# The heads of two cross-attention layers, made inside the self-attention layers before them

### What does this kernel compute?

```python
def L0X(x, cond):                      # cond: the context; 16 heads of 16
    q = heads(x @ Wq + bq)
    k, v = split(cond @ Wkv + bkv)     # all 8 * 64 context rows are keys of every token
    q, k = fq_sym(q, per row and head), fq_sym(k, per row and head)    # 8-bit levels
    v = fq_sym(v, per feature over all rows)
    a = fq_unsigned(softmax(q @ k.T * scale))
    return merge(a @ v) @ Wp + bp

def L2X(query, kv):                    # linear attention, per sequence
    k, v = split(kv @ Wkv.T)
    q, k = phi(query @ Wq.T), phi(k)   # phi(t) = t + 1 where t > 0, else exp(t)
    summary, ksum = k.T @ v, k.sum(0)  # per head; needs the context only
    return (q @ summary / (q @ ksum + eps) * sigmoid(query @ Wg.T + bg)) @ Wo.T
```

### What does the change do?

A helper object is made before the self-attention. Its tiles lie behind the cross-attention's weights in `weights_b`, so they live across both layers, and its own semaphores do too; they are cleared in a block of their own after both.

For L0: the context's keys and values are projected in slots 1 and 3 of L0A, their quantisation is spread over later slots of VectorE, ScalarE and GpSimd, and the first sequence of L0X is turned, projected and quantised in the last nine slots of L0A, where there are no more scores. The key quantisation takes two row tiles at a time. L0X begins with its slots. For L2: the context projection goes into L2A's first block, the feature map into two places of its pipeline, the eight sums into its last block, whose two output projections are also reordered around the squares. L2X loses its first block. All loads of weights are started in the same places as before, that of the next layer at the start of L0X's and L2X's first remaining block.

```diff
+class CrossHead(Apart):
+    def pe_keys(self, pe, m):                        # 2 calls, 4 matmuls 128x256 each
+        if m == 0:
+            pe.wait_ge(self.loaded, 16)
+        for j in range(2):
+            t = 2 * m + j
+            last = project(pe, c.bank(4 + m)[:, j * DM:(j + 1) * DM], lambda k: ctxT[:, k, t * P:(t + 1) * P],
+                           lambda k: w["wk"][:, k, :])
+        last.then_inc(self.k_made, 1)
...
 # L0A, TensorE's slots
+                    if s == 1:
+                        for m in range(2):
+                            H.pe_keys(pe, m)
+                        H.pe_values(pe, 0)
+                    if s == 3:
+                        H.pe_values(pe, 1)
+                        pe.wait_ge(H.k_taken, 2)
+                    if s == 5:
+                        pe.wait_ge(H.vT_ready, KC)
...
+                    if s == U + 1:
+                        pe.wait_ge(exp_ready, U)
+                        for t in range(H.KT):
+                            H.pe_turn_keys(pe, t)
+                    if s == U + 3:
+                        pe.wait_ge(first_ready, U)
+                        pe.wait_ge(second_ready, U)
+                        for m in range(2):
+                            H.pe_turn_values(pe, m)
...
+                    if s >= U + PAIRS - 1:
+                        H.pe_turn_queries(pe, s - (U + PAIRS - 1))
 # L0A, VectorE's slots
+                    for m in range(2):
+                        for piece in range(3):
+                            if s == KEYS_AT + 6 * m + 2 * piece:
+                                H.vec_quantise_keys(v, m, piece)
+                    if s in (VALUES_AT, VALUES_AT + 2):
+                        H.vec_value_scale(v, (s - VALUES_AT) // 2)
...
 # L0X, TensorE
                 pe.wait_ge(S.loaded, 16)
-                for t in range(KT):
-                    project(pe, c.bank(t)[:, 0:DM], lambda k: ctxT[:, k, t * P:(t + 1) * P],
-                            lambda k: w["wk"][:, k, :]).then_inc(k_made, 1)
-                for f in range(KC):
-                    project(pe, c.bank(4 + f), lambda k: w["wv"][:, k, f * P:(f + 1) * P],
-                            lambda k: ctxT[:, k, :]).then_inc(v_made, 1)
...
                 for s in SLOTS:
+class ContextSums(Apart):
+    def vec_min(self, v):                            # VectorE, L2A's step 15
+        v.eng.wait_ge(self.kv_taken, SEQS)
+        v(v.eng.tensor_scalar(flat(self.km), flat(self.kk), 0.0, None, ALU.min), self.k_min, free=True)
...
 # L2A, first block: TensorE, ScalarE; then the pipeline; then the last block
                 for j in range(TT):
                     pe_qk(pe, j)
+                K.pe_project(pe)                     # 32 matmuls 128x256
                 pe_v(pe)
...
                 S.act_xT(a)
+                K.act_take(a)
...
+                    if u == 16:
+                        K.act_exp(a)
...
-                for j in range(TT):
-                    pe_y(pe, j)
+                pe_y(pe, 0)
                 pe_squares(pe)
+                pe_y(pe, 1).then_inc(yo_made, 1)
+                K.pe_sum(pe)
...
-                S.vec_norm_of(v, SEQS)
+                S.vec_norm_stats(v)
+                for s_ in range(5):
+                    K.vec_sum(v, s_)
+                S.vec_norm_scale(v, SEQS)
+                for s_ in range(5, SEQS):
+                    K.vec_sum(v, s_)
+def attention_and_cross(attn, shared, rest):
+    def run(core, n, prefetch, prefetch_cross, *prefetch_ffn):
+        with shared(core, n + 1) as K:
+            attn(core, n, prefetch, K)
+            rest(core, n + 1, prefetch_cross, *prefetch_ffn, K)
+            K.clear()
+    return run
```

More of the change, by code:

```diff
@@ L365, in turn_probs, with __init__, place @@
     return pe.transpose(out[:, 2 * P:3 * P], p[:, 2 * P:3 * P], ident)
-def sublayer_l0_attn(core, n, prefetch):
+class Apart(Sublayer):
+    def __init__(self, core, n, tag, at):
+        self.core, self.nc = core, core.nc
+        self.ctx = ExitStack()
+        self.sems = []
+        self.tag = tag
+        self.w = Views(core.region[n % 2], BLOBS[n][1])
+        self.loaded = core.loaded[n]
+        self.tail = core.region[n % 2][:, at:]
+        self.used = 0
+    def place(self, shape, dt=F32):
+        n_ = columns(shape) // (1 if dt is F32 else 2)
+        ap = self.tail[:, self.used:self.used + n_]
+        self.used += n_
+        if dt is not F32:
+            ap = ap.bitcast(dt)
+        if len(shape) == 2:
+            ap = ap.rearrange("p (a b) -> p a b", a=shape[0])
+        if len(shape) == 3:
+            ap = ap.rearrange("p (a b c) -> p a b c", a=shape[0], b=shape[1])
+        return ap
@@ L379, in sublayer_l0_attn @@
         i = s // PAIRS + ahead
+        if (what, i) in (("X", SEQS), ("Q", SEQS)):
+            continue
         if 0 <= i < SEQS:
@@ L418, in pe_side @@
                 pe.wait_ge(side_vec, vec_through(steps[m - 1]))
-            if what == "X":
+            if what in ("X", "HX"):
                 if i == 1:
                     pe.wait_ge(c.x_rest, 32)
+                at = TT if what == "HX" else (i + 1) * TT
+                if what == "HX":
+                    pe.wait_ge(row_ready, 1)
                 for k in range(KC):
                     for j in range(TT):
-                        last = pe.transpose(halves[:, k, j * P:(j + 1) * P], c.X[:, (i + 1) * TT + j, k * P:(k + 1) * P], c.k["ident"])
+                        last = pe.transpose(halves[:, k, j * P:(j + 1) * P], c.X[:, at + j, k * P:(k + 1) * P], c.k["ident"])
+            elif what == "HQ":
+                for j in range(TT):
+                    last = project(pe, halves[:, j, :], lambda k: c.XT[:, k, j * P:(j + 1) * P], lambda k: H.w["wq"][:, k, :])
             elif what in ("Q", "K"):
@@ L468, in vec_side @@
             e.wait_ge(side_made, number[x] + 1)
-            if what == "Q":
+            if what == "HQ":
+                v(e.tensor_tensor(H.row, halves, over(H.w["bq"], TT), ALU.add), side_vec)
+            elif what == "Q":
                 for ch in range(KC):
@@ L618, in _ @@
                         S.vec_norm_scale(v, i + 1, i)
+                        if i == 0:
+                            eng.sem_inc(row_ready, 1)
+                    for m in range(2):
+                        for piece in range(3):
[3 more added lines that the diff above has]
+                        H.vec_value_scale(v, (s - VALUES_AT) // 2)
+                    if s in (VALUES_AT + 4, VALUES_AT + 6):
+                        H.vec_output_weights(v, (s - VALUES_AT - 4) // 2)
+                    if s in (U + 1, U + 2):
+                        H.vec_query_scales(v, s - U - 1)
+                    if s == U + 3:
+                        for m in range(2):
+                            H.vec_values(v, m)
             @block.gpsimd
             def _(g):
+                p = Counted(g, H.pool_step)
+                p(g.memset(H.kparts, 0.0), free=True)
+                p(g.memset(H.rq, 0.0))
                 g.wait_ge(S.loaded, 16)
                 for i in range(SEQS):
+                    if i in (4, 5):
+                        H.pool_parts(p, i - 4)
                     if i:
@@ L667, in sublayer_l0_cross @@
             i = s // PAIRS + ahead
-            if 0 <= i < SEQS and (what, i) not in steps:
+            if 0 <= i < SEQS and (what, i) != ("T1", 0):
                 step_at[s] = (what, i)
@@ L778, in vec_side @@
                     e.wait_ge(q_parts, TT * i)
[L779 removed]
+                v(e.tensor_tensor(row, halves, over(w["bq"], TT), ALU.add), side_vec)
             else:
@@ L852, in scores @@
                     b, j, m = place(p)
[L853 to L856, removed]
+                    if m == 0 and b:
                         pe.wait_ge(side_act, act_through((("T0", "T1")[j], b)))
@@ L1265, in sublayer_l0_ffn, with __init__, pe_project, act_take @@
         S.clear()
+class ContextSums(Apart):
+    def __init__(self, core, n):
+        super().__init__(core, n, "L2Xk", width(BLOBS[n][1]) + 3 * F1024)
+        self.CW = P + HEADS // KC
+        self.kk, self.km, self.ke, self.ks = (self.place((SEQS // 2, DM)) for _ in range(4))
+        self.vv = self.place((SEQS // 2, KC, self.CW))
+        self.KVall = self.place((SEQS, KC, self.CW))
+        self.kv_made, self.kv_taken, self.k_min, self.k_exp, self.k_ready, self.sum_made, self.sum_ready, self.v_filled = self.sem(
+            "kv_made", "kv_taken", "k_min", "k_exp", "k_ready", "sum_made", "sum_ready", "v_filled")
+        self.banks = (3, 4, 5, 7)
+        self.sum_banks = (1, 2, 3, 4)
+    def pe_project(self, pe):
+        c, w = self.core, self.w
+        pe.wait_ge(self.loaded, 16)
+        for m in range(SEQS // 2):
+            bank = c.bank(self.banks[m])
+            ctx = lambda k: c.k["cT"][:, k, 2 * m:2 * m + 2, :].rearrange("p s m -> p (s m)")
+            project(pe, bank[:, 0:DM], ctx, lambda k: w["wk"][:, k, :])
```

(46 more changed lines are left out.)

324 lines of the change are left out of this document (174 added, 150 removed).

### Where does the old version spend its time?

One profiled execution on the slowest core, in us unless ns is written; L12 is line 12 of the kernel. 1 busy time (PEld: TensorE's weight loads), 2 busy tenths in 40 slices (PEclk: granted clock), 3 DMA queues, 4 the chain that ended last, 5 costly groups with the idle time before them and its releaser, 6 DMA issues. The chain is left out here.

```text
span 3391.5 us, 55655 instructions
## 1 busy us (share of the span) xinstructions
PE 2930.5 (86%) x17032; PEld 2162.0 (64%) x17052; DVE 2438.6 (72%) x7578; ACT 1913.3 (56%) x5799; POOL 688.9 (20%) x1048
## 2 busy tenths in 40 slices
PE   8986774969999999984689867699999999999676
PEld 5763443847777778762267653477777777778555
DVE  5666775458888888677856587667767767767687
ACT  4655885226655565655612237566666666666343
POOL 0004441111111111125422113211111111111132
PEclk9996665989999999996599899799999999999688
DMA  1004776000000000101100104100000000000012
GB/s 67 2 1 96 133 132 162 1 16 1 1 1 1 1 1 1 47 1 54 32 19 2 52 31 128 25 1 1 1 1 1 1 1 1 1 1 1 39 23 52
DMA packets 192549, 96.27 MB, mean 28 GB/s; under 512 B 186240, under 2 KB 190464, under 8 KB 190592
## 3 DMA queue, kind: packets, MB, share of 16 engines
q1 hardware_dynamic: 192256, 92.73, 11.4%
HBM read 44.47 MB, written 2.10 MB: 14 GB/s over the span
## 5 line engine op out<-in xcount | busy, mean ns | idle before, releaser
L2504 POOL TENSOR_TENSOR L3A_rstd<-L3A_ve,s_mhalf 128x4 f32<-128x4 f32 x144 | 145.1, 1008 | 822.4 <-DVE L3A_ve L2464 822.4
L347 PE MATMUL ps<-s_weights_b,s_XT 128*128 128x512 f32 (+1 forms) x640 | 298.0, 595 | 11.3 <-ACT L1A_qn L2439 5.1
L2581 ACT ACTIVATE L3A_probs<-L3A_masked,L3A_negmax 128x128 f32<-128x128 f32 (+1 forms) x512 | 233.1, 467 | 89.3 <-DVE L3A_negmax L2632 89.3
L2551 PE MATMUL ps<-s_weights_b,L3A_OT 128*128 128x256 f32 x1024 | 263.1, 380 | 0.0
L2632 DVE CUSTOM_DVE_ANT_0 L3A_masked<-ps,L3A_hidden,L3A_negrstd 128x128 f32<-128x128 f32 (+1 forms) x512 | 192.5, 414 | 86.4 <-PE ps L2523 75.3
L347 PE MATMUL ps<-s_weights_b,s_Xc 128*128 128x512 f32 x512 | 240.9, 593 | 0.0
L2429 ACT ACTIVATE s_oT<-ps 128x128 bf16<-128x128 f32 x576 | 151.1, 277 | 144.0 <-PE ps L347 143.2
L2488 DVE TENSOR_TENSOR L3A_rot<-ps,L3A_G 128x512 f32<-128x512 f32 x144 | 99.6, 692 | 177.1 <-ACT s_oT L2429 131.1
L918 ACT ACTIVATE L0X_pf<-ps,L0X_bias,L0X_qscale 128x512 int16<-128x512 f32 x256 | 196.3, 783 | 30.9 <-POOL L0X_bias L836 28.8
L950 DVE TENSOR_REDUCE L0X_negmax<-ps 128x2 f32<-128x1024 f32 x128 | 155.2, 1223 | 64.1 <-PE ps L862 62.0
L2504 POOL TENSOR_TENSOR L1A_rstd<-L1A_var,s_mhalf 128x4 f32<-128x4 f32 x80 | 85.4, 1068 | 540.3 <-DVE L1A_var L2459 540.3
(11 more groups left out here) (537 smaller groups left out, 8320.1 us busy)
## 6 DMA issues: line engine op xcount, KB each, us to landing
s_weights_b<-w_L3A SPq DMA_DIRECT2D x1, 9984.0 KB, 27.0
s_weights_b<-w_L1A SPq DMA_DIRECT2D x1, 7936.0 KB, 21.4
s_weights_a<-w_L2F SPq DMA_DIRECT2D x1, 4226.0 KB, 13.6
s_weights_b<-w_L1F SPq DMA_DIRECT2D x1, 3840.0 KB, 12.6
s_weights_b<-w_L3F SPq DMA_DIRECT2D x1, 3136.0 KB, 10.0
s_weights_a<-w_L2A SPq DMA_DIRECT2D x1, 2898.0 KB, 9.6
s_weights_a<-w_L0F SPq DMA_DIRECT2D x1, 2176.0 KB, 8.7
L0X_pT<-L0X_pf SPq DMA_TRANSPOSE x128, 3.2
```

Source lines behind the costliest of these rows:

```text
L347: last = pe.matmul(out, lhs(k), rhs(k), start=(k == 0), stop=(k == n - 1))
L2504: p.tensor_tensor(rstd[:, j, 4 * slot(g):4 * slot(g) + 4], src[:, j, :], c.mhalf[:, 0:4], ALU.pow).then_inc(pow_ready, 1)
L2551: last = pe.matmul(c.bank(3)[:, j * DM:(j + 1) * DM], OT[:, u % 4, j * P:(j + 1) * P], w["wo"][:, h, :], start=(h == 0 and j == 0), stop=( ...
L2581: last = a.activation(pr[:, u % 4, cols], ms[:, u % 2, cols], ACT.Exp, bias=nmx[:, h, j:j + 1], scale=-1.0, accum_out=sm[:, h, j:j + 1])
```

### How fast was the old version?

| What | Value |
|---|---|
| time, median of 3 runs | 3397.97 us (3387.44 to 3399.74) |
| the profiled execution's own time / its span | 3393.72 / 3391.5 us |
| mean granted TensorE clock | 0.898 of full |
| TensorE (PE) matmuls busy | 2930.5 us, 86% |
| VectorE (DVE) busy | 2438.6 us, 72% |
| ScalarE (ACT) busy | 1913.3 us, 56% |
| GpSimd (POOL) busy | 688.9 us, 20% |

### Faster or slower?

Faster: a run takes 0.93% less time than it did.

The changed kernel takes 3363.76 us (median of 4 runs, 3359.80 to 3365.14) against 3398.53 us in the same comparison: a ratio of 0.9907, 95% interval 0.9891 to 0.9923. In a second comparison it took 3362.08 us, a ratio of 0.9913 (0.9895 to 0.9932). The forecast was 3382 us, a gain of 15 to 16 us; the measured one is 28 to 35 us, depending on which of the two comparisons and whether its ratio or its medians are taken. The direction was right. The forecast gave 0.50 to a result within 0.5% and 0.46 to faster by more; the result is faster by 0.9%.

A forecast was written before the change was run, and what follows sets the result against it. Both heads were taken to stand on the path, with TensorE full in one receiving stage (39.04 of 40 us). 45.8 - 8 - 6 - 4 - 5 - 2 - 5.5 - 2 gave about 13 us, called 15: 3382 us, range 3366 to 3395.

The forecast's parts named there:

- The two heads: Starts of L0X (28.5 us) and L2X (17.3 us), claimed on the path: 45.8 us removed, their work going into other stages.
- the added context projections: In L0A, 16 projections of 256 columns and 8 of 512: about 8 us, nearly all on TensorE's path.
- VectorE's inserted pieces: Added VectorE work holding back single slots: an estimated 2 us in L0A and 2 us in L2A.
- The strongest rival of the forecast: Inserted pieces delay both full pipelines' slots and L0A's tail by twice the estimate: 3402 us; no chance of its own given.
- L0A's tail: Key and value transposes, query projection and copies interleaved with L0A's last output chain: 5 us of cost.
- The clearing blocks: The two added blocks that clear semaphores: about 2 us of cost together.
- the load of L0F beside L0X's first transposes: At L0X's start, L0F's weight load shares its queue with the first transposes: 2 us of cost.
- L2A's first block: 32 context projections go in, 7.6 us, with perhaps 1.5 us hidden behind the rotations: 6 us in the sum.
- The moved wait: In L2X, the first reader of L2F's load comes 17.3 us earlier, so VectorE and ScalarE stand about 5.5 us.
- a hope of 2 us: Some waits overlap and a busier TensorE may keep its clock: 15 us gained instead of about 13 us.

### Why the size was forecast at half of what it became, and the direction right

- The two heads stood on the path at their whole length. That step was right: 28.4 us of L0X's start and 17.3 us of L2X's start are gone (15.3 us in the second trace of the kernel before), and the heads' work reappears in L0A and L2A. This is the main cause of the gain. L0A and L0X together went from 553.5-553.9 to 532.1-535.0 us, L2A and L2X from 327.3 to 320.3-322.4 us.

- TensorE in L0A: the forecast took 8 us for the added context projections, since TensorE is busy 39 of 40 us there. It was right in kind and nearly in size. From L0A's first scores to its first norm, the stretch that holds the projections, two traces of each kernel give 49.9 and 49.8 us before and 57.2 and 56.8 after: 6.9 to 7.3 us. With the same projections done twice this stretch took 64.1 us, 7.0 to 7.4 us more again.

- VectorE's inserted pieces were forecast at 2 us in L0A and 2 us in L2A, and cost 0.2 us and nothing. The stretch from the first to the seventh norm of L0A went from 164.8 to 165.0 us, seven sequences of L2A from 162.42 to 162.43 us. These two terms of the sum were mis-sized. VectorE was busy 26 of 40 us before and 29 after in a window of L0A, and a piece here and there disappears behind TensorE. The slack ends, though: with a further 0.69 us in each of 40 consecutive slots about 9.5 us of 27.6 reached L0A's end, and 2.3 us more came from a lower clock in the last output chain. The strongest rival of the forecast, 3402 us, rested on these pieces and the tail costing twice their terms. Nothing of it happened. Its number doesn't follow from the terms either: doubling the pieces and the tail adds 9 us to 3382 and gives 3391 us; with the projections doubled too it would be 3405 us.

- L0A's tail was forecast to grow by 5 us. It grew by 2.4 us (from the seventh norm to L0X's start 21.5, then 23.9 us). The chain's own TensorE work ran at the full clock: its last product took 1.99 us instead of 3.78 us, and the four transposes ahead of it 0.63 instead of 1.09 us, 2.3 us together. Without this the tail would have grown by about 4.7 us (an estimate from these durations), close to the forecast's 5. So the low cost of the tail was luck as far as the forecast goes: it had said only that a busier TensorE may keep its clock. Filling the old tail with unread TensorE work did not reproduce it (the last product still took 3.51 us), and with more VectorE work in the changed L0A it was gone (3.78 us) though the added tail work was the same. What holds the clock was not found.

- The clearing blocks and the load of L0F beside L0X's first transposes were forecast at 2 us each, and can't be found. From its first scores to its end L0X took 272.24 us before and 271.81 us after, with one of the clearing blocks inside; the other one follows L2X's last norm, and from there to the next layer it takes 1.9 us before and after. These two terms were priced without a row, and were 0.

- L2A's first block: 6 us forecast; from its start to the next block's first matmul 17.9 us became 23.3 (second traces 18.6 and 23.3), 4.7 to 5.4 us. L2A as a whole varies by as much without any edit ahead of its last block: 227.9 and 228.0 us in the changed kernel, 224.9 us with later readers in L2X, 222.6 us with its last block in the old order. What differs lies ahead of the layer's first norm, where the clock over 15 us was 0.66 in the changed kernel and 0.77 and 1.00 in the other two.

- The moved wait was forecast at 5.5 us and appeared: VectorE idles 4.55 us and ScalarE 4.01 us for the load of L2F's weights, which lands 12.8 us after its issue while the pipeline wants it 8 us after. With these readers one step later the wait vanished and the kernel took 3355.16 us, a ratio of 0.9887 against 0.9907 and 0.9913. L2X itself shrank by only 0.8 to 2.9 us, since the pipeline's second norm then came 2.4 us later after its first: the readers, 2.3 us on VectorE, stand in that step now. In the stage the term was right: from its first transpose to its end L2X took 88.5 us in both traces of the kernel before and 94.4 and 92.3 us after, 5.9 and 3.8 us more.

- Stages without edits were left out of the sum but for a hope of 2 us. They gave 4.9 and 2.8 us in two pairs of traces; 2.2 us of that, in the last two layers, came both times. The forecast had no term for this: a stage that starts at another moment sees the granted clock fall and rise at other points. Pure delays show it without any other edit. A 9.1 us delay ahead of L1A made the span only 5.9 us longer. With a 4.8 us delay ahead of L2F the later stages were 3.5 us shorter in sum, and the last two layers took 231.6 us, as in the changed kernel and not as in the kernel before (233.8 us); 197 us into them the clock was 0.92 over 11.6 us with the delay and with the change, and 0.79 without. With L2's half of the change alone, L3A, whose code is the same, took 1009.2 instead of 1012.2 us at a mean clock of 0.91 instead of 0.80 in its first 50 us. The Trainium skill, "TensorE: Matmul & The Clock Gate", section "The HAM clock gate", says that the watch on TensorE's activity runs freely and isn't reset when a kernel starts, so that the moment of the change of clock varies; the trace agrees in that L0A of one and the same kernel took 263.2 us in one execution, with a mean clock of 0.66 between 18 and 28 us, and 260.4 us in another with a clock of 1.00.

Put together, for the first and the second pair of traces: the heads took 45.8 and 43.7 us and the gain was 28.2 and 30.8 us. That leaves 17.6 and 12.9 us of cost, where the forecast's terms came to 32.5. In L0 the terms came to about 18 us (projections 8, pieces 2, tail 5, queue 2, one clearing block 1), and 9.6 and 7.1 us were measured. In L2 they came to about 14.5 us (first block 6, pieces 2, moved wait 5.5, clearing 1), and 12.4 and 8.2 us were measured. The rest of the span gave 4.4 and 2.4 us, for which there was no term but the hope. So the forecast was too small mainly because the pieces, the tail, the queue and the clearing in L0 were priced at 10 us and cost under 3.

### What carries over to other kernels?

A head or a tail in which engines hand one chain around is worth moving into a full pipeline even if that pipeline's busiest engine is full: the chain's length is saved, and only the full engine's own added work is paid (here 7 us of projections for 28 us of head). Price each moved piece by the engine it lands on, near its duration on the full one and near nothing on one at two thirds, and look for loads whose readers now come too early. On a kernel of many stages, compare stage by stage and with at least two traces of each version, because TensorE's clock moves stages with identical code by 1 to 5 us, and a difference of a few us in the total need not be the edit's.

### What was not expected of the hardware?

- A delay can cost less than its length: after 4.8 us of added waiting the later stages ran 3.5 us shorter, and the span was 2.8 to 3.4 us longer. After 9.1 us it was 5.9 us longer.
- The kernel before repeated its late stages within 0.1 us in two traces, and so did the changed kernel its last two layers, at another value (231.5 instead of 233.8 us). A pure delay of 4.8 us moved the kernel before to the changed kernel's value (231.6 us). The effect of the starting moment is partly a property of the kernel and not only of the execution.
- The last output chain of L0A ran at a granted clock of 1.00 (2.4 GHz) in the changed kernel and of 0.50 (1.2 GHz) with 0.69 us more of VectorE work in 40 earlier slots, with the same TensorE work around it (1.99 and 3.78 us for the same product).
- Of 0.69 us pieces added on VectorE in every slot, at 34.1 us busy of 40, about a third of their time reached the path while VectorE was still not full.
- At the start of the kernel the recorded clock and the durations disagree: a product took 3.78 us at a granted clock of 1.00, and elsewhere 1.99 us at 1.00.
